# The first routing of a two-layer network: a slot table built on TensorE in place of indirect scatters

### What is the reference?

```python
E, K, H, I, CAP = 64, 8, 512, 192, 128
x = hidden_states.reshape(-1, H)                       # 2048 tokens, layer-normed before
probs = softmax(x @ gate_w.T)
w, sel = top_k(probs, K);  w = w / sum(w)
eid = sel.reshape(-1);     tok = repeat(arange(T), K)
oh  = one_hot(eid, E)
pos = sum(cumsum(oh, axis=0) * oh, axis=-1) - 1        # the token's place in its expert
valid = pos < CAP;         slot = where(valid, pos, CAP)
xin = zeros((E, CAP + 1, H)).at[eid, slot].set(x[tok]); inp = xin[:, :CAP]
h   = silu(einsum('ech,ehi->eci', inp, wg)) * einsum('ech,ehi->eci', inp, wu)
out = einsum('eci,eih->ech', h, wd)
y   = zeros((T, H)).at[tok].add(out_pad[eid, slot] * (w * valid))
```

### What does the change do?

The scatters, `table0` and its load go away. The place of a token in its expert is written as two digits, 8·a + b with a below 16 and b below 8. For every tile VectorE makes one-hot tensors of both digits for all 64 experts (`L` of 128 x 64 x 16 and `one` of 128 x 64 x 8), ScalarE multiplies `one` with the token number less 2048, GpSimd multiplies it with the token's weights, and TensorE adds up `L` transposed times `R` over the tiles, 8 experts at a time, in two PSUM banks. A mask and 8 more matmuls bring the diagonal blocks into the table `tab`, 128 places by 64 experts, in SBUF, where `experts` reads it. Top 8, softmax and counting are done for 8 tiles at a time (two halves) and no longer tile by tile: `match_replace` takes out the chosen logits, and counts over earlier tiles come from matmuls with a matrix of ones. The stages of a tile are written out in Python loops and not in hardware loops.

```diff
-BIG = 1048576.0
 MAGIC = 12582912.0
-def route0(nc, io, X, K, S, mean, rstd):
+TAKEN = -3.0e38
+SA, SB = 16, 8
+def route0(nc, io, X, K, S, mean, rstd, tab):
     ident = K["ident"]
     E = io["m0_gate_w"].shape[0]
-    TOP = 8
+    HALF = NT // 2
+    EG = P // SA
+    NGR = E // EG
+    RING = 3
+    VALS = 2
...
-            pool.wait_ge(inited, 16)
-            def scatter(i, g, u):
-                pool.wait_ge(pair_ready, i + 1)
-                pool.sem_inc(apart, 1)
-                for k in range(TOP):
-                    pool.indirect_dma_start(
-                        out=S["table0"].rearrange("c b w -> (c b) w"),
-                        out_offset=bass.IndirectOffsetOnAxis(ap=rowi[:, u % 2, k:k + 1], axis=0),
-                        in_=pair[:, u % 2, k, :], in_offset=None, bounds_check=P * E - 1, oob_is_err=False)\
-                        .then_inc(scattered[u % 2], 16)
-            tiles(pool, scatter)
...
+            nc.gpsimd.memset(rowa[:], 0.0).then_inc(made, 1)
+            nc.gpsimd.memset(own[:], 1.0).then_inc(made, 1)
+            nc.gpsimd.memset(pick[:], 0.0).then_inc(made, 1)
+            nc.gpsimd.iota(digit_a[:], [[1, SA]], base=1, channel_multiplier=0,
+                           allow_small_or_imprecise_dtypes=True).then_inc(made, 1)
+            nc.gpsimd.iota(digit_b[:], [[1, SB]], base=0, channel_multiplier=0,
+                           allow_small_or_imprecise_dtypes=True).then_inc(made, 1)
+            nc.gpsimd.iota(tokc[:], [[P, NT]], base=-NTOK, channel_multiplier=1,
+                           allow_small_or_imprecise_dtypes=True).then_inc(made, 1)
...
+            nc.gpsimd.affine_select(out=rowa[:], in_=rowa[:], compare_op=ALU.not_equal, fill=1.0, base=0,
+                                    pattern=[[-SA, EG], [-1, SA]], channel_multiplier=1).then_inc(shaped, 1)
+            nc.gpsimd.affine_select(out=own[:], in_=own[:], compare_op=ALU.is_ge, fill=0.0, base=0,
+                                    pattern=[[-SA, EG]], channel_multiplier=1).then_inc(shaped, 1)
+            pool.wait_ge(shaped, 3)
+            nc.gpsimd.affine_select(out=own[:], in_=own[:], compare_op=ALU.is_ge, fill=0.0, base=SA - 1,
+                                    pattern=[[SA, EG]], channel_multiplier=-1).then_inc(shaped, 1)
+            for i in range(NT):
+                u = i % RING
+                if i % HALF == 0:
+                    pool.wait_ge(weighed, i // HALF + 1)
+                pool.wait_ge(one_ready, i + 1)
+                if i >= RING:
+                    pool.wait_ge(tabled, i - RING + 1)
+                nc.gpsimd.tensor_tensor(R[:, u, 1, :, :], one[:, u, :, :],
+                                        ex[:, i, :].unsqueeze(2).broadcast_to([P, E, SB]), ALU.mult).then_inc(R_weight, 1)
...
+            def turn(i):
                 pe.wait_ge(normed, i + 1)
...
+                xv = xn[:, i % 4, :].rearrange("q (p c) -> q c p", c=HC)
+                if i >= 2:
                     pe.wait_ge(xT_ready, i - 1)
                 for c in range(HC):
...
+                    last = nc.tensor.transpose(ps_t[:, i % 2, c * P:c * P + P], xv[:, c, :], ident[:])
                 last.then_inc(turned, 1)
+            def logit(i):
                 pe.wait_ge(xT_ready, i + 1)
...
+                k = i % HALF
                 for c in range(HC):
...
+                    last = nc.tensor.matmul(ps_l[:, i // HALF, k * E:k * E + E], xnT[:, i % 2, c * P:c * P + P],
+                                            wraw[:, c, :], start=(c == 0), stop=(c == HC - 1))
                 last.then_inc(logits, 1)
...
+            for i in range(NT + 1):
+                if i < NT:
+                    turn(i)
+                if i > 0:
+                    logit(i - 1)
+            pe.wait_ge(made, 9)
+            for v in range(2):
+                nc.tensor.matmul(ps_b[:, v, :], zeros[:, 0:P], zeros[:], start=True, stop=False)
+            pe.wait_ge(shaped, 4)
+            for h in range(2):
+                pe.wait_ge(sel_ready, h + 1)
+                k = slice(HALF * h, HALF * h + HALF)
+                nc.tensor.matmul(ps_p[:, h, :], upper[:], sel[:, k, :].rearrange("p n e -> p (n e)"),
+                                 start=True, stop=False)
+                if h == 1:
+                    for j in range(HALF):
+                        nc.tensor.matmul(ps_p[:, h, :].rearrange("p (n e) -> p n e", e=E), ones[:],
+                                         sel[:, j:j + 1, :].broadcast_to([P, HALF, E]), start=False, stop=False)
+                for d in range(1, HALF):
+                    last = nc.tensor.matmul(ps_p[:, h, d * E:HALF * E], ones[:],
+                                            sel[:, HALF * h:HALF * h + HALF - d, :].rearrange("p n e -> p (n e)"),
+                                            start=False, stop=(d == HALF - 1))
+                last.then_inc(pos_ready, 1)
+            for i in range(NT):
+                u = i % RING
+                pe.wait_ge(L_ready, i + 1)
+                pe.wait_ge(R_tok, i + 1)
+                pe.wait_ge(R_weight, i + 1)
+                for g in range(NGR):
+                    at = g % (NGR // 2) * P
+                    last = nc.tensor.matmul(ps_b[:, g // (NGR // 2), at:at + P],
+                                            L[:, u, EG * g:EG * g + EG, :].rearrange("p e a -> p (e a)"),
+                                            R[:, u, :, EG * g:EG * g + EG, :], start=False,
+                                            stop=(i == NT - 1 and g % (NGR // 2) == NGR // 2 - 1))
+                last.then_inc(tabled, 1)
+            pe.wait_ge(masked, 2)
+            for b in range(SB):
+                last = nc.tensor.matmul(ps_t[:, 0, 0:P], pick[:, b, :, :].rearrange("p a b -> p (a b)"), diag[:, :, b],
+                                        start=(b == 0), stop=(b == SB - 1))
+            last.then_inc(gathered, 1)
...
+                nc.scalar.activation(xnT[:, i % 2, :], ps_t[:, i % 2, :], ACT.Copy).then_inc(xT_ready, 1)
+                if i == HALF + 1:
+                    nc.scalar.activation(lg[:, 0:HALF, :].rearrange("p n e -> p (n e)"), ps_l[:, 0, :], ACT.Copy)\
+                        .then_inc(lg_ready, 1)
+            act.wait_ge(logits, NT)
+            nc.scalar.activation(lg[:, HALF:NT, :].rearrange("p n e -> p (n e)"), ps_l[:, 1, :], ACT.Copy)\
+                .then_inc(lg_ready, 1)
+            for h in range(2):
+                k = slice(HALF * h, HALF * h + HALF)
+                act.wait_ge(shifted, h + 1)
+                nc.scalar.activation(ex[:, k, :], ex[:, k, :], ACT.Exp).then_inc(e_ready, 1)
+            act.wait_ge(made, 9)
+            for i in range(NT):
+                u = i % RING
+                act.wait_ge(one_ready, i + 1)
+                if i >= RING:
+                    act.wait_ge(tabled, i - RING + 1)
+                nc.scalar.activation(R[:, u, 0, :, :], one[:, u, :, :], ACT.Copy, scale=tokc[:, i:i + 1]).then_inc(R_tok, 1)
...
+            for i in range(NT):
+                u = i % 4
+                if i >= 4:
+                    dve.wait_ge(turned, i - 3)
+                    dve.wait_ge(stored[u], 16 * (i // 4))
+                nc.vector.tensor_scalar(xn[:, u, :], X[:, i, :], mean[:, i:i + 1], rstd[:, i:i + 1],
+                                        ALU.subtract, ALU.mult).then_inc(normed, 1)
+            dve.wait_ge(shaped, 4)
+            c(nc.vector.tensor_reduce(rowsum[:], rowa[:].rearrange("p e a -> p a e"), AX.X, ALU.add))
+            for b in range(SB):
+                ins = nc.vector.tensor_copy(pick[:, b, :, b], rowsum[:])
+            c(ins)
+            shape = [P, HALF, E]
+            def choose(h):
+                k = slice(HALF * h, HALF * h + HALF)
+                dve.wait_ge(lg_ready, h + 1)
+                for i in range(HALF * h, HALF * h + HALF):
+                    ins = nc.vector.max(m8[:, i, :], lg[:, i, :])
+                c(ins)
+                nc.vector.tensor_tensor(ex[:, k, :], lg[:, k, :], m8[:, k, 0:1].broadcast_to(shape), ALU.subtract)\
+                    .then_inc(shifted, 1)
+                for i in range(HALF * h, HALF * h + HALF):
+                    ins = nc.vector.match_replace(lg2[:, i, :], m8[:, i, :], lg[:, i, :], TAKEN)
+                c(ins)
+                c(nc.vector.tensor_tensor(sel[:, k, :], lg[:, k, :], lg2[:, k, :], ALU.is_gt))
+                dve.sem_inc(sel_ready, 1)
+            def weigh(h):
+                k = slice(HALF * h, HALF * h + HALF)
+                dve.wait_ge(e_ready, h + 1)
+                c(nc.vector.tensor_tensor(ex[:, k, :], ex[:, k, :], sel[:, k, :], ALU.mult))
+                c(nc.vector.tensor_reduce(esum[:, k], ex[:, k, :], AX.X, ALU.add))
+                c(nc.vector.reciprocal(esum[:, k], esum[:, k]))
+                nc.vector.tensor_tensor(ex[:, k, :], ex[:, k, :], esum[:, k].unsqueeze(2).broadcast_to(shape), ALU.mult)\
+                    .then_inc(weighed, 1)
+            def split(h):
```

(227 more changed lines are left out.)

31 lines of the change are left out of this document (1 added, 30 removed).

### Where does the old version spend its time?

How to read it: one execution, slowest core, us unless ns; L and a number is a source line. 1 busy time by engine, 2 the same in 40 slices (tenths; PEclk the granted TensorE clock), 3 DMA queues, 4 the chain that set the end, 5 groups by cost and what they waited for, 6 DMA issues and landing times. The chain is left out here.

```text
span 2582.4 us, 33326 instructions
## 1 busy us (share of the span) xinstructions
PE 2003.6 (78%) x8808; PEld 1196.4 (46%) x8808; DVE 1181.9 (46%) x2320; ACT 840.4 (33%) x1570; POOL 1040.5 (40%) x1123
## 2 busy tenths in 40 slices
PE   4759999995330998995386999649999999799960
PEld 2412323222320554553383545638787878645530
DVE  6977888882651111112532555733333333211325
ACT  1116666663000222221013554223333333234323
POOL 2322333332776444454441334444545444321126
PEclk9969999997555999998555555579999999999985
DMA  5453344430015999997678653593101000192238
GB/s 156 159 115 70 89 96 88 96 83 29 30 53 188 278 290 295 301 301 210 184 218 169 126 115 58 188 353 123 49 0 49 0 17 0 40 343 86 95 93 147
DMA packets 254407, 347.35 MB, mean 135 GB/s; under 512 B 40701, under 2 KB 156125, under 8 KB 254301
## 3 DMA queue, kind: packets, MB, share of 16 engines
q1 hardware_dynamic: 198340, 263.92, 35.0%
q0 software_dynamic: 30512, 57.31, 9.8%
q10 hardware_dynamic: 25472, 25.17, 3.9%
HBM read 240.70 MB, written 105.63 MB: 134 GB/s over the span
## 5 line engine op out<-in xcount | busy, mean ns | idle before, releaser
L797 DVE TENSOR_REDUCE sm_negm<-sm_ps_m 128x1 f32<-128x512 f32 x512 | 329.4, 687 | 80.7 <-PE sm_ps_m L692 78.8
L770 ACT ACTIVATE sm_P<-sm_ps_s 128x1024 f32<-128x1024 f32 x256 | 248.2, 1021 | 144.9 <-PE sm_ps_s L701 143.5
L2603 POOL TENSOR_TENSOR dn_wp<-dn_w,dn_wm 128x1024 fp32r<-128x1024 f32 x64 | 154.1, 2409 | 246.0 <-DVE dn_wm L2544 246.0
L692 PE MATMUL sm_ps_m<-sm_K,sm_Q 105*128 105x512 bf16 x512 | 182.1, 398 | 39.3 <-DMA sm_K<-scr_mk 22.5
L2488 PE MATMUL dn_ps_g<-dn_dT,dn_wp 128*128 128x512 f32 x768 | 186.7, 392 | 28.9 <-POOL dn_wp L2603 28.5
L2474 PE MATMUL dn_ps_o<-dn_wdp,dn_hp 128*128 128x512 f32 x768 | 186.2, 392 | 5.4 <-DVE dn_hp L2564 5.4
L2488 PE MATMUL dn_ps_u<-dn_dT,dn_wp 128*128 128x512 f32 x768 | 184.5, 389 | 0.0
L2558 DVE TENSOR_TENSOR dn_h<-dn_g,dn_ps_u 128x512 f32<-128x512 f32 x64 | 44.0, 687 | 305.4 <-ACT dn_g L2520 305.4
L1580 PE MATMUL m0e_ps_g<-m0e_wgu,m0e_xeT 128*128 128x384 f32 x512 | 181.3, 498 | 0.0
L2488 PEld LDWEIGHTS dn_ps_g<-dn_dT,dn_wp 128*128 128x128 f32 x768 | 145.4, 190 | 60.3 <-issue 28.7
L2474 PEld LDWEIGHTS dn_ps_o<-dn_wdp,dn_hp 128*128 128x128 f32 x768 | 144.6, 189 | 37.0 <-issue 6.6
(11 more groups left out here) (353 smaller groups left out, 3603.9 us busy)
## 6 DMA issues: line engine op xcount, KB each, us to landing
m0e_wgu<-in_L_ffn_wg SPq DMA_DIRECT2D x64, 384.0 KB, 6.8
m0e_wgu<-in_L_ffn_wu SPq DMA_DIRECT2D x64, 384.0 KB, 7.8
m0e_wdn<-in_L_ffn_wd SPq DMA_DIRECT2D x64, 384.0 KB, 6.6
sm_Q<-scr_qs SPq DMA_DIRECT2D x192, 64.0 KB
sm_K<-scr_ks SPq DMA_DIRECT2D x192, 64.0 KB
mx_ks<-scr_xT ACTq DMA_DIRECT2D x24, 512.0 KB, 12.8
mx_qs<-scr_xT SPq DMA_DIRECT2D x24, 512.0 KB
scr_o<-f1e_oe SPq DMA_DIRECT2D x39, 256.0 KB, 2.0
```

The costliest lines, as they stand in the source:

```text
L692: nc.tensor.matmul(ps_m[:, bank(place(k)), :], Q[0:MAXROW, u, h, t * P:t * P + P], Kk[0:MAXROW, u, h, :], start=True, stop=True).then_inc( ...
L770: nc.scalar.activation(Pe[:, 2 * (s % 2) + hp, :, :], ps_s[:, hp, :, :], ACT.Exp)\
L797: nc.vector.tensor_reduce(negm[:, u % 2, k:k + 1], ps_m[:, bank(place(k)), :], AX.X, ALU.max, negate=True).then_inc(m_read, 1)
L2603: nc.gpsimd.tensor_tensor(wp[:, u, 1], w[:, :, :, bass.ds(P * ic, P)], wm[:], ALU.subtract)\
```

### What were the times without the change?

| | before |
|---|---|
| median of 3 runs | 2583.67 us |
| profiled execution: its time | 2584.08 us |
| profiled execution: span of the core | 2582.4 us |
| mean granted TensorE clock | 0.826 |
| busy: PE, DVE, ACT, POOL | 2003.6, 1181.9, 840.4, 1040.5 us |
| `L932`, the scatters to the table: 128 instructions | 127.9 us busy, 57.1 us idle just before them |
| first and last scatter start | 650.2 us, 817.3 us |

### Did it help?

Change in run time: -3.7%.

The kernel after took 2488.25 us, the median of 4 runs (2476.62 to 2492.66), and the kernel before 2585.35 us, also the median of 4 (2580.54 to 2587.67): a ratio of 0.9627, 95% interval 0.9605 to 0.9649, 97.1 us less. The forecast was 2501 us in a range of 2486 to 2528 us, so the time lies inside it, near its low end.

What follows compares the result with a forecast made beforehand. The prediction took GpSimd's indirect scatters to bound the 188 us routing stage. Terms of 38, 20, 37 and 10 us made 105 us, giving back 83 us: likeliest 2501 us, between 2486 and 2528 us.

Steps and rivals of the forecast that it cites:

- What bounded the stage: Routing stage before the experts: GpSimd's stream of 128 indirect scatters, 0.97 us each plus 0.30 us of issue, bounds it.
- the clearing of the sums: In the routing stage: it moves earlier and stays hidden, with no time of its own in the sum.
- Turning and gate matmuls: Start of the routing stage, 16 tiles: 3.1 us a tile at half clock, 50 us, perhaps 30 at full; 38 taken.
- Top 8, counting, digits and weights: Routing before the table loop, second half's share: short vector operations and 16 bf16 matmuls, about 20 us.
- The table loop: Building the table over 16 tiles: VectorE at most 2.1 us a tile, GpSimd's 1.27 us hidden behind it; 37 us taken.
- TensorE in the loop: Eight matmuls a tile hide at full clock; at half clock, 435 ns each, 3.5 us a tile sets a 55 us pace.
- The end: After the table loop: mask, 8 matmuls and the end of the block, 10 us.
- The sum: Whole routing stage: 105 us against 188, which gives back 83 us.
- The way to the slower side: TensorE at half clock, loads and matmuls not overlapping, 0.8 us per table matmul: stage 195 us, kernel 2591 us; slower 0.02.

### Why the prediction came out right, with two terms off

**What bounded the stage: right.** It was GpSimd's issue of 128 indirect scatters, 0.97 us each with 0.30 us between them, 10.2 us for a tile's eight. With them left out of the old kernel, and a fixed table in their place, the routing took 120.2 us in place of 188.2 and the kernel 2511.25 us in place of 2584.28, a ratio of 0.9717 (0.97 to 0.9733). VectorE's 54 us of waiting for their landing was an effect: with four buffers for row numbers and pairs in place of two, 34.8 us of it were left, and the stage took the same 188.2 us and the kernel 2581.76 us. So the main cause of the measured gain is that the scatters are gone: 68.0 of the 88.5 us that the routing gave back.

**The other 20.5 us.** The old routing without scatters kept VectorE at work for 105.3 us and then waited for the clearing of the sums, which starts only after the last store. In the new kernel VectorE's last operation ends 98.0 us after its first, table loop included, 7.3 us less. The stores and the clearing start early and hide, which saves about 12 us (13.1 us lay between VectorE's end and the next block there, 1.1 us here), and there is no table to load, 1.2 us (1.76 us from the block's start to the first row number there, 0.6 here). That these 20.5 us split so is read from two timelines; no run took them one at a time.

**Turning and gate matmuls, 38 us forecast: too much.** From the first normalization to the last gate matmul it was 32.3 us. The forecast took 3.1 us a tile at half clock, by adding up the busy times of two groups that stood apart in the old stage. Back to back they took 2.45 us a tile at 1.2 GHz and 1.35 us at 2.4 GHz (start to start of the transposes), since each group starts 0.2 us before the recorded end of the one ahead. The granted clock was 0.50 all through the old stage, where TensorE was busy for 12.5 of 20 us at first and for about a third of the time later. In the new one, where it was busy all the time, it rose to 1.00, but only when ten of the 16 tiles had been turned.

**Top 8, counting, digits and weights, 20 us forecast: near.** 15.6 us, from the last gate matmul to the first comparison of the table loop.

**The table loop, 37 us forecast: the step that failed, 44.2 us measured.** The forecast said that GpSimd's 1.27 us a tile would hide behind VectorE's 2.1 us. They don't overlap freely. The 128x512 comparison took 1.50 us on average and the multiplication 1.98 us, a tile 2.62 us. (The 1.27 us were those of an addition of the same size; this multiplication was never run with VectorE idle.) GpSimd's multiplication starts 0.15 us into VectorE's large comparison (1.21 us, the same with and without GpSimd at work) and ends 0.9 us after it; the next small comparison is on record from the end of the large one, but ends only 0.55 us after the multiplication. The very first small comparison, before GpSimd began, took 0.69 us. With the multiplication moved to VectorE the small comparison fell to 0.68 us and the tile to 2.34 us, though VectorE then does one operation more. The Trainium skill says so in "SBUF — State Buffer", section "SBUF: two separate sides": the ports that VectorE and GpSimd share are "an **exclusive lock**, not a bandwidth split", and an operation of VectorE with two inputs in SBUF needs them against a GpSimd operation that reads SBUF. Both operations here are of that kind, and this case's traces agree: 1.50 us with GpSimd reading, 0.68 us without. That it is a lock on the ports was not tried apart; what the runs show is that GpSimd's multiplication holds the comparison up.

**TensorE in the loop: the danger was real, but short.** The forecast feared 3.5 us a tile at half clock, and the loop did begin at half clock: 3.5 us a tile (26 records in 5.64 us, 16 to a tile), slower than VectorE's 2.62 us. The clock rose to 1.00 about 6 us into TensorE's part, at which a tile took it 2.0 us, and it caught up within four tiles (10.17 us); VectorE never waited for it (0.0 us idle). That the size was met is luck: the forecast priced a matmul at the 435 ns of one transpose of the old stage, yet four of those took only 1.12 us together, and a table matmul leaves two records and not one.

**The end, 10 us forecast: 7.5 us.**

**The sum: right by terms that cancel.** 38 + 20 + 37 + 10 = 105 us was forecast and 32.3 + 15.6 + 44.2 + 7.5 = 99.7 us measured. The loop's 7 us too much were hidden by the others. The way to the slower side (half clock throughout, 0.8 us for each table matmul) did not come: even at half clock a table matmul took 0.44 us, and from 692.5 us on the clock was granted in full.

**Why the median fell by 97.1 us and the routing by 88.5.** No run shows that the rest is the change's. The experts' stage took 375.1 us in the profile of after and 380.0 in that of before, but 379.4 us when the same kernel after ran again and 377.9 us in the old kernel with four buffers. When both kernels ran again, on one chip, the medians lay 91.4 us apart (2492.84 and 2584.28 us; ratio 0.964, 0.9613 to 0.9667). So how near the time comes to the forecast's 2501 us or to the low end of its range is partly run-to-run variation.

### What carries over to other kernels?

Before taking an engine's wait for the cause, ask what paces the thing that it waits for: here a wait of 54 us on landed DMAs was worth nothing, and a row with 0.97 us of work and 0.30 us of "issue" before it, 128 times over, was worth 68 us. The stream itself took 163 us and was worth only 68, because VectorE's work behind it still took 105 us, and the clearing of the sums came after that. A small table that many indirect DMAs would write, one column of 128 rows at a time, can be built with comparisons and matmuls in SBUF, and the new loop's price (44 us) must be set against what the whole stream of issues costs the stage (68 us here) and not against one of them. When work is given to GpSimd in order to relieve VectorE, price the pair together: here a comparison and a multiplication, each with two inputs in SBUF, cost more side by side than one after the other on VectorE.

### What did the runs show of the hardware?

- GpSimd's help cost more than it gave: a 128x512 f32 multiplication moved from GpSimd (1.98 us) to VectorE (0.68 us) brought the tile of the table loop from 2.62 to 2.34 us, since VectorE's comparison was no longer held up (1.50 to 0.68 us).
- TensorE rose from 1.2 to 2.4 GHz at very different times on the same code, after steady work from 636 us on: at about 658, 652 and 642 us in three profiles. Each tile turned at 1.2 GHz cost 1.1 us more than at 2.4 GHz. In two profiles of the same kernel this went with 2.4 us of the routing.
- In the new kernel's first profile TensorE's clock also fell again within the stage: from 1.00 to 0.50 while it had no matmul between 676 and 687 us, and back to 1.00 at about 692.5 us, some 6 us after its next matmuls had begun. A tile's eight 128-column f32 matmuls took 3.5 us at the low level and 2.0 us at the high one.
- VectorE's consecutive operations that wait for nothing are recorded as starting about 0.08 us before the one ahead ends: 0.68 + 1.22 + 0.68 = 2.58 us of durations took 2.34 us.
